# A graph layer with two expert layers: edge sums split into two halves of the partitions, and an order of pieces per engine in the attention stage

## What was changed

In both stages the sums of even tiles stay in partitions 0 to 41 of psG, and those of odd tiles go to partitions 64 to 105 of the same bank. ScalarE copies the odd half into a new buffer (odd), and VectorE adds it to the even half on the way to part. In the attention stage the single list gives way to one list for each engine, in which each piece has a place (a number in slots); a block's pieces now reach from -0.2 to 14.0 slots after its start, and a new block still begins every eight slots. The PSUM banks of block pieces are taken by least recent use. The loads of edge features and of queries have a semaphore each, with their own places. The product of zeros that opens the accumulation of the gelu layer's second half is kept.

```diff
 # expert stage: TensorE
-for t in tiles(i):
-    last = t == tiles(i)[-1]
-    if last and 1 <= i < JOINED_FROM:
+follows = 1 <= i < JOINED_FROM
+second = i * TP + 1
+for t in (i * TP, second, i * TP + 3, i * TP + 2) if follows else tiles(i):
+    at = t % 2 * (P // 2)
+    if follows and t == i * TP + 2:
         nc.tensor.matmul(psG[0:1, 0:D], g.follow[0:WG, i - 1:i], part[:, (i - 1) % SUMS, :], start=False, stop=False)
     pe.wait_ge(got[t % RING0], 16 * (t // RING0 + 1))
-    ins = nc.tensor.matmul(psG[0:WG, 0:D], oh[:, i % 3, t % TP, :], hg[:, t % RING0, :], start=(t % TP == 0), stop=last)
+    ins = nc.tensor.matmul(psG[at:at + WG, 0:D], oh[:, i % 3, t % TP, :], hg[:, t % RING0, :], start=(t <= second), stop=(t >= tiles(i)[-1] - 1))

 # expert stage: ScalarE, then VectorE
-nc.scalar.copy(part[:, b % SUMS, :], psG[0:WG, 0:D]).then_inc(s.part_ready, 1)
+nc.scalar.copy(odd[:, b % 2, :], psG[P // 2:P // 2 + WG, 0:D]).then_inc(s.odd_ready, 1)
+def add_halves(i):
...
+    nc.vector.tensor_tensor(part[:, i % SUMS, :], psG[0:WG, 0:D], odd[:, i % 2, :], ALU.add).then_inc(s.part_ready, 1)

 # attention: TensorE, the same split
+        at = t % 2 * (P // 2)
...
+        ins = nc.tensor.matmul(psG[at:at + WG, 0:H * VW], oh[:, i % 3, t % TP, :], kv[:, t % (RINGC * TP), 0:H * VW],
+                               start=(t <= second), stop=(t >= tiles(i)[-1] - 1))

 # attention: the order
-SEGMENTS = (
-    (("att", 0),),
-    (("wo", 0),),
-    (("turnN", 0), ("f", 0), ("f", 1), ("y", 0), ("f", 2), ("y", 1)),
...
+SLOT1 = {
+    "PE": (("sums", -0.271), ("feat", -0.236), ("cols", -0.027), ("turnS", 0.247), ("carry", 0.444), ("turnR", 0.580), ("ends", 0.830), ("ques", 0.900)),
+    "DVE": (("carry", -0.498), ("add", -0.280), ("sub", -0.216), ("rows", -0.102), ("halves", 0.049), ("weigh", 0.145), ("max0", 0.160), ("scan", 0.184), ("max1", 0.229), ("mul", 0.311), ("back", 0.449), ("red", 0.629)),
+    "ACT": (("odd", -0.123), ("exp", 0.044), ("pw", 0.245), ("feat", 0.502), ("scale", 1.507)),
+    "SP": (("masks", -0.355), ("loadE", -0.087), ("store", 0.737), ("loadQ", 0.819)),
+}
+BLOCK1 = {
+    "PE": (("att", 0, -0.093), ("wo", 0, 0.425), ("turnN", 0, 1.334), ("f", 0, 2.377), ("f", 1, 2.442), ("f", 2, 2.513), ("y", 0, 2.976),
...
+           ("A", 7, 13.769), ("C", 6, 13.823), ("C", 7, 13.913)),
...
+}
+def order1(slots, engine):
+    out = []
+    for b in range(NC):
+        at = start1(b, slots)
+        if engine == "SP":
+            out.append((at - 1, "load", b, min(max(at - 1 - LAG, 0), NG)))
+        out += [(at + place, what, b, e) for what, e, place in BLOCK1[engine]]
+    for i in range(slots):
+        out += [(i + place, what, i, 0) for what, place in SLOT1[engine]]
+    out.sort(key=lambda piece: piece[0])
+    return [piece[1:] for piece in out]

 # attention: a bank for each block piece
-                if unit == "y":
-                    n = 2
-                elif unit == "f":
-                    n = e % 2
-                else:
-                    n, turn_of = turn_of, (turn_of + 1) % 3
+                n = min((n for n in range(3) if n not in held), key=lambda n: used_at[n])

 # attention: the loads of a group
-    pe.wait_ge(in_got[i % INS], 64 * (i // INS + 1))
+    pe.wait_ge(in_got[i % INS], 32 * (i // INS + 1))
...
+    pe.wait_ge(eft_got[i % INS], 32 * (i // INS + 1))
```

More of the change, by code:

```diff
@@ L1028, in stage_sums_experts @@
             part = m.sb("part", [WG, SUMS, D])
+            odd = m.sb("odd", [WG, 2, D])
             qrow = m.sb("qrow", [P, WQ])
@@ L1742, in stage_attention @@
         in_got = [m.cleared_sem(f"in_got{b}") for b in range(INS)]
+        eft_got = [m.cleared_sem(f"eft_got{b}") for b in range(INS)]
         oh_got = [m.cleared_sem(f"oh_got{b}") for b in range(3)]
@@ L1762, in stage_attention @@
         psCol, psCarry = psT[:, P:P + 2], psT[0:1, P + 4:P + 4 + H * VW]
[L1763 to L1768, removed]
[L1769 to L1776 removed]
+        orders = {engine: order1(0 if redo else SLOTS, engine) for engine in SLOT1}
+        assert redo or all(e > DONE_AFTER[b] for what, b, e in orders["SP"] if what == "load")
+        bank, before, last = {}, {}, {}
+        used_at, held, when = [-3, -2, -1], set(), 0
+        for what, b, e in orders["PE"]:
+            for unit in {"att": ("turnA",), "wo": ("wo",), "turnN": ("turnN",), "f": ("f",), "turnX": ("turnX",), "A": ("A",),
+                         "logits": ("logits",), "mix": ("gateT", "bias"), "C": ("C",), "y": ("y",)}.get(what, ()):
+                when += 1
+                if unit == "y" and e > 0:
+                    if e == FK - 1:
+                        held.clear()
+                        used_at[bank["y", b, 0]] = when
+                    continue
+                n = min((n for n in range(3) if n not in held), key=lambda n: used_at[n])
+                if unit == "y":
+                    held.add(n)
+                used_at[n] = when
                 bank[unit, b, e] = n
@@ L1933, in weigh, with add_halves @@
                                             ALU.mult).then_inc(s.pv_ready, 1)
[L1935 to L1960, removed]
+                def add_halves(j):
+                    dve.wait_ge(s.odd_ready, j + 1)
+                    if j >= 3:
+                        dve.wait_ge(s.stored, 16 * (j - 2))
+                        if joins(j - 2):
+                            dve.wait_ge(s.joined, 16 * joins(j - 2))
+                    nc.vector.tensor_tensor(part[:, j % 3, :], psG[0:WG, 0:H * VW], odd[:, j % 2, :], ALU.add).then_inc(s.part_ready, 1)
                 def moments(v, st, mo, t, var_ready):
@@ L2064, in program @@
                         dve.wait_ge(s.filled, 1)
-                    for what, b, e in order:
-                        if what == "slotA":
-                            slot(b)
+                    for what, b, e in orders["DVE"]:
+                        if what == "carry":
+                            i, j = b, b - LAG
+                            if 0 < j < NG and j % SGG == 0:
+                                carry(j)
+                        if what == "rows":
+                            i, j = b, b - LAG
+                            if (n := softmax(i, 1)) is not None:
+                                rows(n)
+                                factor(n)
+                        if what == "add":
+                            i, j = b, b - LAG
+                            if i < NG:
+                                add(i)
+                        if what == "scan":
+                            i, j = b, b - LAG
+                            if (n := softmax(i, 0)) is not None:
+                                scan(n)
+                        if what == "sub":
+                            i, j = b, b - LAG
+                            if (n := softmax(i, 2)) is not None:
+                                subtract(n)
+                        if what == "mul":
+                            i, j = b, b - LAG
+                            if i < NG:
+                                multiply(i)
+                        if what == "back":
+                            i, j = b, b - LAG
+                            if (n := softmax(i, 0)) is not None:
+                                scan_back(n)
+                        if what == "max0":
+                            i, j = b, b - LAG
+                            if (n := softmax(i, 1)) is not None:
+                                columns(n)
+                                maximum(n, 0)
+                        if what == "red":
+                            i, j = b, b - LAG
+                            if i < NG:
+                                reduce(i)
+                        if what == "max1":
+                            i, j = b, b - LAG
+                            if (n := softmax(i, 1)) is not None:
+                                maximum(n, 1)
+                        if what == "weigh":
+                            i, j = b, b - LAG
+                            if 0 <= j + 1 < NG:
+                                weigh(j + 1)
+                        if what == "halves":
+                            i, j = b, b - LAG
+                            if 0 <= j < NG:
+                                add_halves(j)
@@ L2128, in program @@
                         features(0)
[L2129 to L2136, removed]
+                    for what, b, e in orders["ACT"]:
+                        if what == "exp":
+                            i, j = b, b - LAG
+                            if (n := softmax(i, 2)) is not None:
+                                act.wait_ge(s.fac_in, n + 1)
+                                nc.scalar.activation(fac[:, n % 2, :], fac[:, n % 2, :], ACT.Exp).then_inc(s.fac_ready, 1)
+                                act.wait_ge(s.d_ready, n + 1)
+                                nc.scalar.activation(p[:, n % 2, :, :], p[:, n % 2, :, :], ACT.Exp).then_inc(s.p_ready, 1)
+                        if what == "pw":
```

(98 more changed lines are left out.)

124 lines of the change are left out of this document (33 added, 91 removed), and 16 rows, old and new, of tables (BLOCK1, SEGMENTS).

## The computation

```python
x = x + gnn0(layernorm(x))    # out[dst] += (W[type] x)[src], plus x @ loop_weight + bias
x = x + ffn0(layernorm(x))    # 6 experts of three layers, the best 2 by a router
x = x + gnn1(layernorm(x))    # attention over edges, then a gelu layer of 1024
x = x + ffn1(layernorm(x))    # 8 experts of two layers, the best 2

# gnn1, its attention
q, k, v = xn @ Wq + bq, xn @ Wk + bk, xn @ Wv + bv             # 8 heads of 32
ep = edge_features @ We + be
scores = (q[dst] * (k[src] + ep)).sum(-1) * scale * edge_weight
ex = exp(scores - segment_max(scores, dst)[dst])
out = segment_sum(ex / segment_sum(ex, dst)[dst] * v[src], dst) @ Wo + bo
```

## The kernel as it stood

| | before |
|---|---|
| median of 3 runs | 1918.76 us (1914.73 to 1923.57) |
| profiled execution, its own time | 1916.03 us |
| span in the profile | 1914.6 us |
| TensorE matmul busy (PE) | 1631.4 us, 85% |
| TensorE weight load (PEld) | 1046.9 us, 55% |
| VectorE (DVE) busy | 966.5 us, 50% |
| ScalarE (ACT) busy | 584.5 us, 31% |
| GpSimd (POOL) busy | 793.6 us, 41% |
| edge sums of the expert stage (L1432), matmul | 176.1 us |
| edge sums of attention (L2201), matmul | 173.0 us |

### One profiled run, no edit

The page is one execution under the profiler, slowest core; times in us unless marked ns, Lnnn a source line. Parts: engine busy times, 40 slices in busy tenths (PEclk is TensorE's granted clock), DMA queues, the critical chain, the costliest instruction groups (busy, mean ns, idle before and its releaser), DMA issues.

```text
span 1914.6 us, 22799 instructions
## 1 busy us (share of the span) xinstructions
PE 1631.4 (85%) x6693; PEld 1046.9 (55%) x6693; DVE 966.5 (50%) x2252; ACT 584.5 (31%) x1377; POOL 793.6 (41%) x769
## 2 busy tenths in 40 slices
PE   5998797599898999985376899989998989989886
PEld 2554253254454555563233666767676666766675
DVE  6532531131433335344677667766767667674222
ACT  3111021131221323231222434344443444442331
POOL 1000766667765762000766544454444445420000
PEclk9999788699898999998567999999999999999898
DMA  8365545445646545012888655454545455431000
GB/s 269 154 200 198 149 128 168 134 128 153 188 126 169 161 121 155 1 61 91 272 246 263 181 150 151 135 158 142 159 141 161 141 146 147 140 87 34 20 6 8
DMA packets 191806, 270.01 MB, mean 141 GB/s; under 512 B 28564, under 2 KB 156273, under 8 KB 189105
## 3 DMA queue, kind: packets, MB, share of 16 engines
q1 hardware_dynamic: 147665, 144.74, 24.1%
q0 software_dynamic: 44000, 123.64, 23.3%
HBM read 196.22 MB, written 72.06 MB: 140 GB/s over the span
## 4 chain that ended last, share of the span: by engine, by line
PE 35%; DVE 7%; ACT 3%; issue 3%; DMA 2%; POOL 1%; SPq 1%; POOLq 0%; DVEq 0%
PE att_psR L2316 8%; PE att_psR L2343 7%; PE att_psG L2201 5%; PE att_psR L2291 4%; PE att_psR L2300 4%; POOL att_kv L1823 1%; PE att_psQ L2177 1%; PE att_psE L2184 1%; PE att_psR L2277 1%; DVE att_stat L1965 1%; PE att_psR L2249 1%; PE att_psR L2254 1%; PE att_psR L2335 1%; PE att_psG L2200 1%; DVE att_n L1976 1%
## 5 line engine op out<-in xcount | busy, mean ns | idle before, releaser
L1823 POOL DMA_INDIRECT att_kv<-table_kv,g_srcI x314 | 358.4, 1141 | 506.6 <-PE att_psG L2201 273.5
L1134 POOL DMA_INDIRECT ex_hg<-table_h,z_idx x314 | 312.1, 994 | 159.7 <-issue 84.0
L1432 PE MATMUL ex_psG<-ex_hg,ex_oh 128*42 128x256 f32 x628 | 176.1, 417 | 38.8 <-DMA ex_hg<-table_h,z_idx 20.2
L2316 PE MATMUL att_psR<-att_t,g_mw 128*128 128x256 f32 (+1 forms) x640 | 177.1, 427 | 18.9 <-ACT att_t L2155 18.9
L2201 PE MATMUL att_psG<-att_kv,att_oh 128*42 128x264 f32 x628 | 173.0, 417 | 2.1 <-issue 1.2
L2316 PEld LDWEIGHTS att_psR<-att_t,g_mw 128*128 128x128 f32 x640 | 132.0, 214 | 46.9 <-issue 28.8
L1843 DVE TENSOR_TENSOR att_kv<-att_kv,att_epb 128x1024 f32<-128x1024 f32 x79 | 96.4, 1220 | 111.3 <-ACT att_epb L2112 104.0
L2343 PE MATMUL att_psR<-g_mw,att_h 128*128 128x256 f32 x640 | 150.5, 383 | 0.0
L1432 PEld LDWEIGHTS ex_psG<-ex_hg,ex_oh 128*42 128x42 f32 x628 | 68.2, 125 | 145.4 <-issue 62.9
L747 PE MATMUL tab_psH<-e_u,tab_xT 128*128 128x512 f32 x320 | 142.5, 598 | 4.4 <-DVE e_u L528 4.4
L2343 PEld LDWEIGHTS att_psR<-g_mw,att_h 128*128 128x128 f32 x640 | 122.9, 193 | 20.1 <-issue 3.3
(11 more groups left out here) (308 smaller groups left out, 2453.5 us busy)
## 6 DMA issues: line engine op xcount, KB each, us to landing
table_h<-tab_hs SPq DMA_DIRECT2D x20, 1024.0 KB, 4.0
att_eft<-in_eft SPq DMA_DIRECT2D x158, 64.0 KB
ex_db<-table_dst SPq DMA_DIRECT2D x79, 126.0 KB
table_ohT<-ex_ohT SPq DMA_DIRECT2D x79, 126.0 KB
att_ohT<-table_ohT SPq DMA_DIRECT2D x79, 126.0 KB
table_oh<-ex_oh SPq DMA_DIRECT2D x79, 84.0 KB, 3.6
att_oh<-table_oh SPq DMA_DIRECT2D x79, 84.0 KB
ex_hg<-table_h,z_idx POOLq DMA_INDIRECT x314, 3.6
```

The costliest lines, as they stand in the source:

```text
L1134: nc.gpsimd.indirect_dma_start(hg[:, t % RING0, :], None, d.h[:, :], bass.IndirectOffsetOnAxis(ap=g.idx0[:, t:t + 1], axis=0)).then_inc(go ...
L1432: ins = nc.tensor.matmul(psG[0:WG, 0:D], oh[:, i % 3, t % TP, :], hg[:, t % RING0, :], start=(t % TP == 0), stop=last)
L1823: nc.gpsimd.indirect_dma_start(kv[:, t % (RINGC * TP), H:H + 2 * D], None, d.kv[:, :], bass.IndirectOffsetOnAxis(ap=g.srcI[:, t:t + 1], ax ...
L2316: ins = nc.tensor.matmul(out[:, c * CB:c * CB + used(b)], g.mw1[:, e, k, c * P:(c + 1) * P], t3[:, k, 0:used(b)], start=(k == 0), stop=(k ...
```

## Timing with the edit

Faster: a run takes 5.8% less time than it did.

The kernel after takes 1808.47 us (median of 4 runs, 1806.26 to 1814.0) against 1919.64 us of the kernel before in the same session; the ratio is 0.9424 (95% interval 0.9396 to 0.9452). The forecast was 1829 us, in a range of 1755 to 1900.

A forecast was written before the change was run, and what follows sets the result against it. TensorE was taken to bound attention (busy 86 to 88 of every 96 us), with gathers a floor in the expert stage. 1919 - 92 (split) - 23 (orders) + 25 (new waits, longer queue, slower chain) = 1829 us, range 1755 to 1900.

The forecast's parts named there:

- a net loss of 2: Attention's orders per engine: 23 us of TensorE waits removed, 25 us returned by new waits, VectorE's longer queue and a slower chain.
- That matmuls for different halves run side by side: Edge sums of both stages: eight turns become five, saving 3/8 of 349 us of TensorE time, or 131 us.
- Half of the expert stage's share, 33 us: Expert stage: half of the 66 us saved on TensorE's edge sums reaches the end.
- the gathers as the floor: Expert stage: gathers feeding the sums, about 1 us of GpSimd each, set a floor of their own.
- Nine tenths of attention's share, 59 us: Attention stage, bounded by TensorE: nine tenths of the 65 us saved on its edge sums reaches the end.
- The orders worth 23 us, returned by 25 us of new waits: Attention: orders, split loads and a second block remove 23 us; new waits, VectorE's longer queue and slower chain return 25.
- the three waits named: TensorE's waits in attention for features, evicted activations and the carry row: some 46 us, about half to go.
- VectorE's addition, 0.4 us a group on an engine with room: Both stages: adding the halves costs VectorE perhaps 0.4 us per group, 32 us a stage, on an engine with room.

## Review

### Why the prediction was right in its total, and where its steps were not

The measured time, 1808.5 us, lies 20 us below the forecast of 1829 and inside its range, and the direction was forecast. Its two parts were mis-sized in opposite directions: the split brought 52 us once the orders were there, and not 92, and the orders brought 55 by themselves, where a net loss of 2 was put down. That the total came so near is luck.

**The main cause.** Two things were needed together. With the sums back in one half and the new orders kept, the kernel took 1860.6 us (55 us saved from about 1916 on that chip). With the split alone under the old single list it took 1898.4 us (17 us saved). With both it takes 1808.5, some 110 us saved: about 38 us more than the two parts apart bring in sum. TensorE's ledger over the whole span shows how. The split alone cut its busy time from 1631 to 1561 us and raised its idle time from 283 to 334, so most of what it freed became waiting. Some was lost in another way: in attention the split alone made the edge sums 61 us shorter, but TensorE's other matmuls, as many as before, took 28 us more, at a granted clock of 0.89 in place of 0.94. The orders alone cut idle time from 283 to 242 and busy time by 13. With both, busy time is 1531, idle time 274, and attention's clock 0.92. Once the orders keep TensorE supplied, the split pays 52 us.

**That matmuls for different halves run side by side: right, and its size was close.** The forecast had eight turns of a group become five, because the two passes of one tile follow each other and only neighbours meet: 131 us of TensorE over both stages. A group of eight matmuls went from 1.98 to 1.09 us, which is one matmul of 0.39 us and three steps of 0.23 us, four turns and not five; four are in flight where there were two. Taking the tiles in the sequence 0, 2, 1, 3 left the kernel at 1810 us and the group at 1.10 us, so the pairing does not depend on neighbours: the mechanism as the forecast told it was too narrow. Busy time of the sums fell by 114 us (47.8 in the expert stage and 66.3 in attention). That this is near 131 is in part luck: four turns for eight would by the same sum have been 175, but groups with a carried row take 1.09 us and then 0.64 for their last tile, and some groups of the expert stage ran at the lower clock (1.94 us in place of 1.07).

The Trainium skill, "TensorEngine Tiling (Array Packing)", section "Theoretical Speedup", gives up to 2 times where the small dimension is at most 64. Here it is the 42 rows of an output, and the measured 1.98 / 1.09 = 1.8 agrees. The Trainium skill, "TensorE: Matmul & The Clock Gate", Part 3, section "The mechanism", says that matmuls start and end strictly in program order. For the sequence 0, 2, 1, 3 strict order would leave tiles 0 and 2 to run alone one after the other, seven turns or about 1.75 us by the steps above (an estimate); the 1.10 us of that group doesn't fit it, and the measurement decides.

**Half of the expert stage's share, 33 us: mis-sized, 13 us came.** So much earlier did attention's first sum start; against the kernel with the new orders alone it is 11 us earlier, and the split under the old list brought 8. The 18 groups behind the stage's first, which carry a row, ran from 206 to 310 us before and from 206 to 314 after: nothing gained there. Over most of the stage TensorE was busy for less of the time and waited more. Windows of 245 to 715 us, before and after:

```profile
245.00:715.00 470.00, 407.92 (x1410) 215.86 (x1409) 143.08 (x460) 114.23 (x211) 312.62 (x321) 0.92 0.53 148
```

```profile
245.00:715.00 470.00, 377.89 (x1452) 202.47 (x1450) 173.26 (x551) 116.92 (x214) 329.20 (x331) 0.87 0.57 154
```

Busy time fell by 30 us for only 42 more matmuls started, and the granted clock from 0.92 to 0.87. After an idle stretch of 12 us (358 to 370 us) a group took 1.94 us in place of 1.07, at a granted clock of 0.50, which is 1.2 GHz in place of 2.4:

```profile
369.00:373.00 4.00, 1.94 (x8) 0.71 (x8) 3.44 (x10) 0.00 (x0) 1.84 (x2) 0.50 0.36 88
```

So waiting also made the work behind it longer. The forecast named the gathers as the floor. Behind the 18 groups the runs don't bear that out: with GpSimd's 60 other writes left out, those that add up a row shared by two windows (54 us of GpSimd's time and 60 of waits ahead of them), the stage ended only 9 us earlier, and the gathers then waited 104 us for TensorE's sums. For those 18 groups the floor may hold: from 200 to 312 us GpSimd spent 99 us on gathers and the gaps of 0.3 us between them. Moving VectorE's new addition ahead of the table loads it stood behind removed 57 us of waits without a listed releaser ahead of the sums and gained nothing (1811.8 us), since other VectorE results were then waited for. What holds this stage is left open; a likely reading, not shown, is the fixed sequence in which groups and expert blocks alternate.

**Nine tenths of attention's share, 59 us, for the split: wrong as a term by itself.** Under the old list the split shortened attention from its first to its last sum only from 828.6 to 816.1 us. With the new orders it shortened it from 788.3 to 742.2, 46 us. The step that failed is the assumption that a saving on TensorE, because it is busy for 90% of the stretch, turns into time without more ado. Under the old list, of 61 us taken out of the sums 28 went into slower matmuls elsewhere and 21 into idle time. VectorE there stood still for 109 us in all for features that TensorE made at the end of its slot; that this wait is the cause is not shown, as taking it away alone gained nothing (below).

**The orders worth 23 us, returned by 25 us of new waits: wrong.** Alone they gave 54 us of span: 40 between attention's first and last sum (828.6 to 788.3), 12 behind it (128.8 to 117.1), and 2 ahead of it. Between those sums TensorE's idle time fell from 88 to 60 us, a net 28 where the forecast's net was a loss of 2. Some 40 of the blocks' matmuls moved behind the last sum, and that stretch became shorter all the same; the forecast had no term for it. Of the three waits named, two went (33.9 us to 0.3 from first to last sum) and that for edge features grew from 19.0 to 41.3, so the three together fell by only 11 us. Neither of two smaller changes did it: moving the features alone to the front, with the split and the old list, made the kernel slower than before (1964 us), with TensorE waiting 54 us for their loads, which SyncE's list still held behind a store; and packing the blocks into ten slots again, among the new slot pieces and with the split, gave back all but a fraction of the gain (1912 us). Which of the other parts of the orders is needed, such as the choice of PSUM banks, is not separated.

**VectorE's addition, 0.4 us a group on an engine with room: right.** It took 416 to 418 ns. VectorE is busy 77 to 81 of 96 us in attention now, up from 65 to 67.

### What to carry to other kernels

A shortened piece of the busiest engine is worth its time only where that engine is fed; here the lower granted clock that came with the waiting took a share as well. Look at what the other engines wait for as well, and take an order change and a shortening together before judging either alone. Where every engine works through a fixed list, ask what feeds a piece before moving it: making the features earlier, with their load left where it was, cost 66 us here. Products with 42 output rows, as here, can be laid into two halves of the partitions for 1.8 times the pace, at the price of one addition when both halves belong to one sum.

### What the runs showed of the hardware that was not expected

Matmuls whose outputs lie in different halves of the partitions overlapped also when four instructions of one half stood ahead of the first of the other (sequence 0, 2, 1, 3): 1.10 us for eight, against 1.09 with the halves alternating and 1.98 in one half. Within one half the step stayed at 0.23 us, as far as the lengths of groups tell, and a group with four matmuls in one half and two in the other took as long as one with four in each (1.09 us).

With the split under the old list TensorE had less work in attention and waited more, and its mean granted clock there was 0.89 in place of 0.94; the unchanged matmuls took 28 us more (568 to 595 us).
